# Second block of a two-block transformer kernel: one GpSimd add, one copy and one TensorE product change places

## The chip, the cores and the metric

The kernel runs on 1 core of one Trainium2 chip. The metric is the device time of one execution in microseconds (us). A core has five engines with instruction streams of their own, which meet only at semaphores: TensorE (PE) for matmuls and transposes, VectorE (DVE), ScalarE (ACT), GpSimd (POOL), and SyncE (SP), which here only issues DMA transfers. An instruction that waits holds up everything behind it on its engine.

## The reference

Two transformer blocks follow one another on 32 images of 56 x 56 pixels with 96 channels, all in fp32. The first is a shifted-window attention block with cosine attention (7 x 7 windows, 12 heads) and norms behind its branches. The change concerns the second (8 x 8 windows, 6 heads of 16, norms ahead of the branches), which is, cut to what matters:

```python
shortcut = x
xn = layernorm(x, g1, b1)
windows = window_partition(xn, 8)
q, k, v = windows @ w_qkv + b_qkv          # per head, q scaled by 1/sqrt(16)
attn = softmax(q @ k.T)
x = shortcut + (attn @ v) @ w_proj + b_proj
h = layernorm(x, g2, b2)
h = gelu(h @ w_fc1 + b_fc1)                # 96 -> 384
return x + h @ w_fc2 + b_fc2               # 384 -> 96
```

## The kernel before

The first block (`swin_block`) runs to its end and writes its result to a buffer in memory, `between_blocks`; then the second (`plain_block`) reads it. The second block works in 196 groups of 8 windows (512 tokens, four pairs of windows with 128 tokens each). It is one software pipeline over these groups. For each engine there is a function `body(g, phase)`, which lists what the engine does in turn `g`; a step called with offset `d` works on group `g + d`. So in turn `g` the scores of group `g` are made, while the input of `g + 3` is read, the first norm is done for `g + 2`, keys, queries and values for `g + 1`, the mix for `g - 1`, projection for `g - 2`, the first MLP product for `g - 3` and the second for `g - 4`. `run_groups` unrolls 36 turns into the body of a hardware loop, which goes round five times; some turns stand ahead of it and behind it. The order in `body` is written out by hand, and each step waits on the semaphores of what it reads and of what last used the buffer that it writes.

What the change touches:

- **TensorE.** Four PSUM banks matter. `turn` takes three transposes in a turn: the attention output (`turn_mixed`, L1253, group g-2), the second norm's output (`turn_x1`, L1321, g-3) and the first norm's (`turn_x`, L1313, g+2). Each waits until the one before has been copied out; `turn_x1` also waits for `x1_norm`. The dense products share two banks A and B by turns (`free` waits for the last reader): `keys`, `queries` and the `hidden` products (L1213 to L1215, three matmuls each, with operands split in a high and a low part), `values` (L1282), `project` (L1290), `output` (L1305). `scores` (L1233) waits for the keys spread by DMA. `mix` (L1245) multiplies the turned probabilities `probT` with `v_heads` and waits for both.
- **ScalarE.** `copy_turned` (L1363) copies turned probabilities to `probT`, `exponentials` (L1369) makes `prob`, `high_x1` (L1381) copies the turned second norm, `spread_values` (L1390) copies the values into one of the two buffers of `v_heads` and waits for the last `mix` that read that buffer (`mixed_made` of `g + d - 2`), `copy_x` (L1398) copies the turned first norm to `xT`, and `gelu` (L1375). Twice a turn it loads an activation table (L1408, L1415).
- **VectorE.** `shift` (L1441, L1443) takes a maximum and subtracts it; `copy_mixed` (L1519) copies the turned attention output to `mixedT`; `bias_k` (L1454) writes the keys `k_hat` and so frees bank A; `partial_x` (L1503) reads the input.
- **GpSimd.** `residual_x` (L1550) adds the bias row of the projection to the input and keeps it as `x_res`; `power_x1` and `norm_x1` (L1591 to L1603) make `x1_norm`, `power_x` and `norm_x` (L1556 to L1568) make `x_norm`; `residual_x1` (L1585); `high_x` and `low_x` (L1574, L1579) split `xT` for the keys and queries.
- **SyncE.** Its queue is served in order: in each turn four input loads for group n = g + 3 (L1174), which wait for `x_res` and `x_norm` of n - 2; two transfers that spread the keys of n - 2 (L1180), which wait for `k_hat`; and four stores of n - 8 (L1186), which wait for `x2`.

Of the kernel before, what the change touches and what calls it, by code (L numbers as in the profile page):

```python
# [36 lines left out]
ACT = mybir.ActivationFunctionType  # L37
# [83 lines left out]
def exists(group, groups):  # L121
    return not isinstance(group, int) or 0 <= group < groups
# [838 lines left out]
def plain_block(nc, cfg, src, dst, par, const, psum):  # L961
# [13 lines left out]
    with ctx:  # L975
# [5 lines left out]
        def upto(group, index=0, per=1):  # L981
            return count_for(group, index, per, groups)
# [173 lines left out]
        with nc.Block() as block:  # L1156
# [48 lines left out]
            def _(pe):  # L1205

                def body(g, phase):
# [9 lines left out]
                    def free(*uses):  # L1217
                        for name, d, *place in uses:
                            if exists(g + d, groups):
                                pe.wait_ge(did[name], upto(g + d, *place))  # L1220
                                break
# [15 lines left out]
                    def mix(d):  # L1237
                        if exists(g + d, groups):
                            pe.wait_ge(did['v_heads'], upto(g + d))
                            pe.wait_ge(did['probT'], upto(g + d, PAIRS - 1, PAIRS))  # L1240
                            pe.wait_ge(did['mixed'], upto(g + d - 1))
                            for p in range(PAIRS):
                                for hp in range(HP):
                                    for rows in range(0, TT, 32):
                                        last = nc.tensor.matmul(psO[rows:rows + 32, (p * HP + hp) * V:(p * HP + hp + 1) * V], probT[:, p, hp, rows:rows + 32], v_heads[:, parity(d), 2 * p + rows // HALF, hp, :], start=True, stop=True)  # L1245
                            last.then_inc(did['mixed_made'], 1)
# [28 lines left out]
                    def values(d, bank):  # L1275
                        if exists(g + d, groups):
                            pe.wait_ge(did['xT_whole'], upto(g + d))
                            for w in range(WINDOWS):
                                for odd in range(2):
                                    cols = w_qkv[:, 2 * DIM:3 * DIM].rearrange('c (h o d) -> c h o d', o=2, d=D)[:, :, odd, :]  # L1280
                                    out = psM[odd * HALF:odd * HALF + WIN, bank, w * HP * D:(w + 1) * HP * D]
                                    last = nc.tensor.matmul(out, xT[:, parity(d), w * WIN:(w + 1) * WIN], cols, start=True, stop=True)  # L1282
                            last.then_inc(did['v_made'], 1)
# [46 lines left out]
                    free(('hid', -4, 2, CHUNKS), ('x1', -3), ('q_hat', 0))  # L1330
                    queries(1, B)
                    turn_x1(-3)
                    mix(-1)
                    free(('k_hat', 1), ('hid', -4, 1, CHUNKS), ('x2', -5), ('v_heads', 0))
                    values(1, A)
                    free(('q_hat', 1), ('hid', -4, 2, CHUNKS), ('x1', -3))
                    project(-2, B)
                    free(('v_heads', 1), ('k_hat', 1), ('hid', -4, 1, CHUNKS), ('x2', -5))
# [13 lines left out]
            def _(act):  # L1352

                def body(g, phase):
# [22 lines left out]
                    def high_x1(d):  # L1377
                        if exists(g + d, groups):
                            act.wait_ge(did['x1_turned'], upto(g + d))
                            act.wait_ge(did['fc1_made'], upto(g + d - 1, CHUNKS - 1, CHUNKS))  # L1380
                            nc.scalar.activation(x1T_high[:, :], psT[0:DIM, 0:NT], ACT.Copy).then_inc(did['x1T'], 1)  # L1381

                    def spread_values(d, bank):
                        if exists(g + d, groups):
                            act.wait_ge(did['v_made'], upto(g + d))
                            act.wait_ge(did['mixed_made'], upto(g + d - 2))
                            for odd in range(2):
                                rows = slice(odd * HALF, odd * HALF + WIN)
                                made = psM[rows, bank, 0:WINDOWS * HP * D].rearrange('r (n d) -> r n d', d=D)
                                last = nc.scalar.activation(own_heads(parity(d), odd), made, ACT.Copy)  # L1390
                            last.then_inc(did['v_heads'], 1)
# [6 lines left out]
                            nc.scalar.activation(xT[0:DIM, parity(d), 0:NT], psT[0:DIM, 0:NT], ACT.Copy).then_inc(did['xT_whole'], 1)  # L1398

                    copy_turned(-1, 2)  # L1400
                    exponentials(0, 0)
                    copy_turned(-1, 3)
                    exponentials(0, 1)
# [15 lines left out]
            def _(dve):  # L1419

                def body(g, phase):

                    def parity(d):
                        return (phase + d) % 2
# [87 lines left out]
                                last = nc.vector.bn_aggr(moments[:, p, :], stats[:, p, :])  # L1512
                            last.then_inc(did['moments'], 1)

                    def copy_mixed(d):
                        if exists(g + d, groups):
                            dve.wait_ge(did['mixed_turned'], upto(g + d))
                            dve.wait_ge(did['proj_made'], upto(g + d - 2))
                            nc.vector.tensor_copy(mixedT[0:DIM, parity(d), :], psT[0:DIM, 0:NT]).then_inc(did['mixedT'], 1)  # L1519

                    shift(0, 0)
                    copy_mixed(-2)
                    shift(0, 1)
                    bias_k(1, A)
                    bias_q(1, B)
# [13 lines left out]
            def _(pool):  # L1539

                def body(g, phase):
# [54 lines left out]
                    def norm_x1(d):  # L1596
                        if exists(g + d, groups):
# [4 lines left out]
                            pool.wait_ge(did['rstd2'], upto(g + d))  # L1602
                            nc.gpsimd.tensor_tensor(x1_norm[:, :, :], x1_norm[:, :, :], bcast(rstd2[:, :], 2, DIM), ALU.mult).then_inc(did['x1_norm'], 1)  # L1603

                    power_x1(-3)
                    norm_x1(-3)
                    power_x(2)
                    norm_x(2)
                    residual_x(1)
                    residual_x1(-3)  # L1610
                    high_x(2)
                    low_x(2)
# [81 lines left out]
```

## Time and profile before

| | us |
|---|---|
| median of 3 runs | 7286.8 (7279.05 to 7288.39) |
| the profiled execution | 7294.14 |
| its span from the first to the last instruction | 7292.3 |
| TensorE busy | 6893.7 (95%) |
| ScalarE busy | 6132.2 (84%) |
| VectorE busy | 5951.8 (82%) |
| GpSimd busy | 5293.3 (73%) |

The second block begins at about 4480 us of the span. The busy times are sums over both blocks; an engine's idle time costs something only where TensorE, or whatever ends last, waits for it. The profile's lines name tiles without their numbers, so `x1_norm` is shown as `plain_x_norm` and `x1_res` as `plain_x_res`; the source line tells them apart. The mean granted clock of TensorE is 0.988 of its full speed.

### The profile page before, as it was taken

To read this page: it belongs to the slowest core of one execution; us is meant where nothing else is said; L and a number is where in the kernel's file an instruction comes from. 1 tells how busy PE (TensorE), PEld (TensorE's weight loads), DVE (VectorE), ACT (ScalarE), POOL (GpSimd) and SP (SyncE) were. 2 spreads that over 40 slices of the span, in tenths; PEclk is the share of its full clock that TensorE was granted. 3 is DMA by queue.
4 is the path that set the end of the run, shared out by engine and by line. 5 is a ranking of instruction groups with operands and counts; after the bars stand their busy time and mean duration, and the time that the engine had idled before them with its cause. 6 is when DMAs were issued, how large, how long until landed. Compare 5 with 4: busy or idle time off the path is not lost. (4 is left out here: it accounts for less than half of the span.)

```text
span 7292.3 us, 343768 instructions
## 1 busy us (share of the span) xinstructions
PE 6893.7 (95%) x127358; PEld 5365.7 (74%) x127358; DVE 5951.8 (82%) x12726; ACT 6132.2 (84%) x11052; POOL 5293.3 (73%) x5958
## 2 busy tenths in 40 slices
PE   6999999999999999999999995999999998999998
PEld 4777777777777777777777774777777777777777
DVE  5888888888888888888888884777777777777776
ACT  5999999999999999999999994777777777777777
POOL 3777777777777777777777775776676676776765
PEclk9999999999999999999999997999999999999999
DMA  0111111111111111111111111111111111111111
GB/s 21 29 30 30 30 30 30 29 29 30 30 29 30 30 29 31 29 28 31 30 30 30 29 28 26 44 46 45 43 45 46 45 46 43 45 46 45 46 45 40
DMA packets 367729, 254.62 MB, mean 35 GB/s; under 512 B 271816, under 2 KB 347336, under 8 KB 366152
## 3 DMA queue, kind: packets, MB, share of 16 engines
q1 hardware_dynamic: 366154, 233.04, 12.4%
q8 instruction: 1060, 17.37, 1.0%
q14 instruction: 515, 4.22, 0.2%
HBM read 78.64 MB, written 77.07 MB: 21 GB/s over the span
## 5 line engine op out<-in xcount | busy, mean ns | idle before, releaser
L880 POOL TENSOR_TENSOR swin_score<-swin_score,swin_top 113x588 f32<-113x588 f32 x1024 | 1204.3, 1176 | 740.6 <-DVE swin_top L752 740.1
L623 ACT ACTIVATE swin_probT<-swin_ps_probs 128x339 f32<-128x339 f32 x2048 | 924.6, 451 | 196.9 <-PE swin_ps_probs L480 176.9
L480 PE MATMUL swin_ps_probs<-swin_ident,swin_prob 113*128 113x113 f32 x6144 | 991.6, 270 | 7.1 <-ACT swin_probT L623 7.1
L480 PEld LDWEIGHTS swin_ps_probs<-swin_ident,swin_prob 113*128 113x128 f32 x6144 | 668.1, 141 | 354.8 <-issue 321.3
L747 DVE TENSOR_TENSOR swin_score<-swin_ps_scores,swin_bias_tab 113x588 f32<-113x588 f32 x1024 | 777.6, 759 | 173.5 <-PE swin_ps_scores L470 172.3
L752 DVE TENSOR_REDUCE swin_top<-swin_score 113x12 f32<-113x588 f32 x1024 | 769.2, 751 | 0.2
L1574 POOL TENSOR_TENSOR plain_xT_high<-plain_xT,plain_one 96x512 fp32r<-96x512 f32 x196 | 203.5, 1038 | 765.0 <-ACT plain_xT L1398 765.0
L629 ACT ACTIVATE swin_prob<-swin_score 113x588 f32<-113x588 f32 x1024 | 719.2, 702 | 5.8 <-POOL swin_score L880 2.9
L783 DVE SCALAR_TENSOR_TENSOR swin_x<-swin_y,swin_y_rstd,swin_x_res 98x96 f32<-98x96 f32 x1024 | 604.1, 647 | 0.8 <-POOL swin_y_rstd L898 0.7
L1441 DVE TENSOR_REDUCE plain_top<-plain_ps_scores 128x6 f32<-128x384 f32 x784 | 429.9, 548 | 192.8 <-PE plain_ps_scores L1233 192.8
L494 PEld LDWEIGHTS swin_ps_mixed<-swin_probT,swin_v_heads 128*32 128x32 f32 x24576 | 422.4, 109 | 223.8 <-issue 145.8
L470 PE MATMUL swin_ps_scores<-swin_k_heads,swin_q_hat 32*64 32x196 f32 (+1 forms) x12288 | 577.7, 347 | 4.8 <-DVE swin_score L747 4.8
L563 PE MATMUL swin_ps_dense<-swin_w_fc,swin_hid 128*98 128x96 f32 x6144 | 575.9, 250 | 1.2 <-ACT swin_hid L700 1.2
L494 PE MATMUL swin_ps_mixed<-swin_probT,swin_v_heads 128*32 128x49 f32 x24576 | 563.0, 210 | 3.0 <-DVE swin_mixedT L760 1.3
L563 PEld LDWEIGHTS swin_ps_dense<-swin_w_fc,swin_hid 128*98 128x98 f32 x6144 | 557.9, 167 | 1.5 <-ACT swin_hid L700 1.5
L1305 PE MATMUL plain_ps_dense<-plain_w_fc,plain_hid 128*64 128x96 f32 x9408 | 446.0, 252 | 71.5 <-ACT plain_v_heads L1390 70.2
L1305 PEld LDWEIGHTS plain_ps_dense<-plain_w_fc,plain_hid 128*64 128x64 f32 x9408 | 409.6, 140 | 105.9 <-ACT plain_v_heads L1390 102.7
L1369 ACT ACTIVATE plain_prob<-plain_score 128x384 f32<-128x384 f32 x784 | 389.0, 520 | 109.0 <-DVE plain_score L1443 102.3
L1363 ACT ACTIVATE plain_probT<-plain_ps_probs 128x384 f32<-128x384 f32 x784 | 383.3, 489 | 112.8 <-PE plain_ps_probs L1262 99.5
L886 POOL TENSOR_TENSOR swin_x_res<-swin_x_in,swin_res_row 98x384 f32<-98x384 f32 x256 | 256.4, 1001 | 290.7 <-DVE swin_x L783 235.2
L1375 ACT ACTIVATE plain_hid<-plain_ps_dense,plain_b_fc 128x512 f32<-128x512 f32 x588 | 404.5, 688 | 71.0 <-PE plain_ps_dense L1215 51.7
L1443 DVE TENSOR_TENSOR plain_score<-plain_ps_scores,plain_top 128x384 f32<-128x384 f32 x784 | 437.1, 558 | 26.9
(191 smaller groups left out, 20517.7 us busy)
## 6 DMA issues: line engine op xcount, KB each, us to landing
swin_k_heads<-swin_k_hat SPq DMA_DIRECT2D x1024, 36.8 KB
plain_x_in<-between_blocks SPq DMA_DIRECT2D x784, 48.0 KB, 2.3
plain_k_heads<-plain_k_hat SPq DMA_DIRECT2D x392, 96.0 KB, 2.1
out_dram<-plain_x SPq DMA_DIRECT2D x784, 48.0 KB
swin_x_in<-in_x SPq DMA_DIRECT2D x224, 136.5 KB
between_blocks<-swin_x SPq DMA_DIRECT2D x224, 136.5 KB
swin_x_in<-in_x SPq DMA_DIRECT2D x224, 19.5 KB
between_blocks<-swin_x SPq DMA_DIRECT2D x224, 19.5 KB
```

The costliest lines, as they stand in the source:

```text
L470: last = nc.tensor.matmul(psS[half * HALF:half * HALF + rows, band, 0:BC], q_hat[part, parity(d), w * WIN:w * WIN + rows], k_heads[part, p ...
L480: last = nc.tensor.transpose(psP[:, n * QT:(n + 1) * QT], prob[0:QT, p, 2 * hp:2 * hp + 2, :].rearrange('p h k -> p (h k)'), ident[0:QT, 0 ...
L494: last = nc.tensor.matmul(psO[32 * band:32 * band + 32, first:first + WIN], v_heads[:, (phase + d) % 4, 2 * p + half, band, n, :], probT[: ...
L563: last = nc.tensor.matmul(psM[0:TT, bank, p * DIM:(p + 1) * DIM], hid[:, c, p * TT:(p + 1) * TT], w_fc2[:, c, :], start=c == 0, stop=c == ...
L623: nc.scalar.activation(to, psP[:, 0:3 * QT], ACT.Copy).then_inc(did['probT'], 1)
L629: nc.scalar.activation(prob[0:QT, p, :, 0:WIN], score[0:QT, p % 2, :].rearrange('p (h k) -> p h k', k=WIN), ACT.Exp).then_inc(did['prob'], 1)
L747: nc.vector.tensor_tensor(score[0:QT, p % 2, :].rearrange('p (b n) -> p b n', b=BANDS), psS[0:QT, :, 0:BC], kind, ALU.add).then_inc(did['s ...
L752: nc.vector.tensor_reduce(top[0:QT, p % 2, :], score[0:QT, p % 2, :].rearrange('p (h k) -> p h k', k=WIN), AX.X, ALU.max).then_inc(did['to ...
L783: last = nc.vector.scalar_tensor_tensor(x1[:, p, :], y[:, p, :], y_rstd[:, p:p + 1], x_res[:, (phase + d) % 4, p, :], ALU.mult, ALU.add)
L880: nc.gpsimd.tensor_tensor(view, view, bcast(top[0:QT, p % 2, :], 2, WIN), ALU.subtract).then_inc(did['shifted'], 1)
L1305: last = nc.tensor.matmul(psM[rows:rows + HALF, bank, p * DIM:(p + 1) * DIM], hid[:, c, p * TT + rows:p * TT + rows + HALF], w_fc2[:, c, : ...
L1443: nc.vector.tensor_tensor(shifted, from_psum, bcast(greatest, 3, WIN), ALU.subtract).then_inc(did['shifted'], 1)
```

## The change

Three steps of the second block change places; nothing is computed otherwise.

1. On GpSimd `residual_x(1)` moves from behind `norm_x(2)` to the head of the turn, ahead of `power_x1(-3)`.
2. `copy_mixed(-2)` moves from VectorE, where it stood between the first and the second `shift`, to ScalarE, between `copy_turned(-1, 2)` and `exponentials(0, 0)`, as an `ACT.Copy` of the same 96 x 512 elements. It waits for the same two semaphores.
3. On TensorE `values(1, A)` moves ahead of `mix(-1)`, together with the wait for bank A (`free`).

```diff
@@ TensorE
                     turn_x1(-3)
-                    mix(-1)
                     free(('k_hat', 1), ('hid', -4, 1, CHUNKS), ('x2', -5), ('v_heads', 0))
                     values(1, A)
+                    mix(-1)
                     free(('q_hat', 1), ('hid', -4, 2, CHUNKS), ('x1', -3))
                     project(-2, B)
@@ ScalarE
+                    def copy_mixed(d):
+                        if exists(g + d, groups):
+                            act.wait_ge(did['mixed_turned'], upto(g + d))
+                            act.wait_ge(did['proj_made'], upto(g + d - 2))
+                            nc.scalar.activation(mixedT[0:DIM, parity(d), :], psT[0:DIM, 0:NT], ACT.Copy).then_inc(did['mixedT'], 1)
+
...
                     copy_turned(-1, 2)
+                    copy_mixed(-2)
                     exponentials(0, 0)
                     copy_turned(-1, 3)
@@ VectorE
-                    def copy_mixed(d):
-                        if exists(g + d, groups):
-                            dve.wait_ge(did['mixed_turned'], upto(g + d))
-                            dve.wait_ge(did['proj_made'], upto(g + d - 2))
-                            nc.vector.tensor_copy(mixedT[0:DIM, parity(d), :], psT[0:DIM, 0:NT]).then_inc(did['mixedT'], 1)
-
                     shift(0, 0)
-                    copy_mixed(-2)
                     shift(0, 1)
@@ GpSimd
+                    residual_x(1)
                     power_x1(-3)
                     norm_x1(-3)
                     power_x(2)
                     norm_x(2)
-                    residual_x(1)
                     residual_x1(-3)
                     high_x(2)
                     low_x(2)
```

GpSimd, from the low part of one turn to the residual add of x1 in the next; first before the change:

```order
L1579 TENSOR_TENSOR plain_xT_low<-plain_xT,plain_xT_high 96x512
L1591 TENSOR_TENSOR plain_var_eps2<-plain_moments2,plain_epsilon 128x4
L1594 TENSOR_TENSOR plain_rstd2<-plain_var_eps2,plain_half_power 128x4
L1600 TENSOR_TENSOR plain_x1_norm<-plain_x1,plain_moments2 128x384
L1603 TENSOR_TENSOR plain_x1_norm<-plain_x1_norm,plain_rstd2 128x384
L1554 REGISTER_ALU
L1556 TENSOR_TENSOR plain_var_eps<-plain_moments,plain_epsilon 128x4
L1559 TENSOR_TENSOR plain_rstd<-plain_var_eps,plain_half_power 128x4
L1565 TENSOR_TENSOR plain_x_norm<-plain_x_in,plain_moments 128x384
L1568 TENSOR_TENSOR plain_x_norm<-plain_x_norm,plain_rstd 128x384
L1548 ISA
L1550 TENSOR_TENSOR plain_x_res<-plain_x_in,plain_res_row1 128x384
```

The same place with the change:

```order
L1579 TENSOR_TENSOR plain_xT_low<-plain_xT,plain_xT_high 96x512
L1548 ISA
L1550 TENSOR_TENSOR plain_x_res<-plain_x_in,plain_res_row1 128x384
L1591 TENSOR_TENSOR plain_var_eps2<-plain_moments2,plain_epsilon 128x4
L1594 TENSOR_TENSOR plain_rstd2<-plain_var_eps2,plain_half_power 128x4
L1600 TENSOR_TENSOR plain_x1_norm<-plain_x1,plain_moments2 128x384
L1603 TENSOR_TENSOR plain_x1_norm<-plain_x1_norm,plain_rstd2 128x384
```

`x_res` is now made right behind the low part and ahead of the four instructions of the second norm, which all stand one instruction later; an `ISA` row is the wait that belongs to it.

TensorE, from the transpose of `x1_norm` to that of `x_norm`, before:

```order
L1321 MATMUL plain_ps_turn<-plain_ident,plain_x1_norm 96x128 x4
L1245 MATMUL plain_ps_mixed<-plain_v_heads,plain_probT 32x34 x48
L1282 MATMUL plain_ps_dense<-plain_w_qkv,plain_xT 64x48 x16
L1290 MATMUL plain_ps_dense<-plain_w_proj,plain_mixedT 64x96 x8
L1305 MATMUL plain_ps_dense<-plain_w_fc2,plain_hid 64x96 x24
L1310 REGISTER_ALU
L1313 MATMUL plain_ps_turn<-plain_ident,plain_x_norm 96x128 x4
```

And with the change:

```order
L1321 MATMUL plain_ps_turn<-plain_ident,plain_x1_norm 96x128 x4
L1282 MATMUL plain_ps_dense<-plain_w_qkv,plain_xT 64x48 x16
L1245 MATMUL plain_ps_mixed<-plain_v_heads,plain_probT 32x34 x48
L1290 MATMUL plain_ps_dense<-plain_w_proj,plain_mixedT 64x96 x8
L1305 MATMUL plain_ps_dense<-plain_w_fc2,plain_hid 64x96 x24
L1310 REGISTER_ALU
L1313 MATMUL plain_ps_turn<-plain_ident,plain_x_norm 96x128 x4
```

Values (L1282) and mix (L1245) have changed places, and all else stands where it stood.

ScalarE, from the table load at a turn's end to the values' copy, with the change (before, the row L1387 isn't there and L1396 is L1390):

```order
L1422 ACT_TABLE_LOAD
L1363 ACTIVATE plain_probT<-plain_ps_probs 128x384
L1387 ACTIVATE plain_mixedT<-plain_ps_turn 96x512
L1367 ISA
L1369 ACTIVATE plain_prob<-plain_score 128x384
L1363 ACTIVATE plain_probT<-plain_ps_probs 128x384
L1367 REGISTER_ALU
L1369 ACTIVATE plain_prob<-plain_score 128x384
L1381 ACTIVATE plain_x1T_high<-plain_ps_turn 96x512
L1396 ACTIVATE plain_v_heads<-plain_ps_dense 64x24x16 x2
```

The copy of the turned attention output comes second, and what is behind it moves one place down.

## Rows read from the trace of the kernel before

**Rows 1.** Windows: a stretch's engines' busy us (instructions), granted clock, DMA share, GB/s.
```profile
5000.00:6000.00 1000.00, 908.39 (x19621) 739.58 (x19618) 748.13 (x2258) 737.73 (x1198) 693.27 (x845) 0.99 0.18 45
```

**Rows 2.** Waits from 5000 to 7000 us: who waited for whom, us, times, longest.
```profile
PE plain_ps_dense L1305 <- ACT plain_v_heads L1390: 51.6, 123, 0.8
PE plain_ps_scores L1233 <- DMA plain_k_heads<-plain_k_hat: 48.9, 88, 1.7
...
PE plain_ps_dense L1282 <- issue: 28.6, 28, 1.8
```

**Rows 3.** Timeline, TensorE, one turn: start us, us, engine, line, operation [idle before].
```profile
6008.67 0.64 PE L1313 MATMUL plain_ps_turn<-plain_ident,plain_x_norm 128*96 128x128 f32 x4
...
6016.18 0.60 PE L1321 MATMUL plain_ps_turn<-plain_ident,plain_x_norm 128*96 128x128 f32 x4
6016.71 1.03 PE L1245 MATMUL plain_ps_mixed<-plain_v_heads,plain_probT 128*32 128x34 f32 x96
6017.73 1.14 PE L1282 MATMUL plain_ps_dense<-plain_w_qkv,plain_xT 128*64 128x48 f32 x32
6018.67 0.88 PE L1290 MATMUL plain_ps_dense<-plain_w_proj,plain_mixedT 96*64 96x96 f32 x16
6019.95 2.20 PE L1305 MATMUL plain_ps_dense<-plain_w_fc,plain_hid 128*64 128x96 f32 x48 [0.41 <-ACT plain_v_heads L1390]
6022.08 0.64 PE L1313 MATMUL plain_ps_turn<-plain_ident,plain_x_norm 128*96 128x128 f32 x4
...
6026.65 1.12 PE L1233 MATMUL plain_ps_scores<-plain_k_heads,plain_q_hat 32*64 32x128 f32 x48 [0.78 <-DMA plain_k_heads<-plain_k_hat]
```

**Rows 4.** Timeline, SyncE's queue, the same turn.
```profile
6019.76 3.62 SPq L1174 DMA_DIRECT2D plain_x_in<-between_blocks  x4
6023.53 1.48 SPq L1180 DMA_DIRECT2D plain_k_heads<-plain_k_hat  x2
```

**Rows 5.** Timeline, ScalarE's copy of xT and GpSimd, the same turn.
```profile
6009.35 0.59 ACT L1398 ACTIVATE plain_xT<-plain_ps_turn 96x512 f32<-96x512 f32 x1 [0.60 <-PE plain_ps_turn L1313]
...
6011.14 1.29 POOL L1579 TENSOR_TENSOR plain_xT_low<-plain_xT,plain_xT_high 96x512 fp32r<-96x512 f32 x1
...
6014.56 0.83 POOL L1603 TENSOR_TENSOR plain_x_norm<-plain_x_norm,plain_rstd 128x384 f32<-128x384 f32 x1
...
6018.30 1.00 POOL L1550 TENSOR_TENSOR plain_x_res<-plain_x_in,plain_res_row 128x384 f32<-128x384 f32 x1
6019.27 0.99 POOL L1585 TENSOR_TENSOR plain_x_res<-plain_x,plain_row_fc 128x384 f32<-128x384 f32 x1
```

**Rows 6.** Timeline, TensorE: first and last of the turns between 5000 and 5990 us.
```profile
5000.66 0.64 PE L1313 MATMUL plain_ps_turn<-plain_ident,plain_x_norm 128*96 128x128 f32 x4
...
5008.62 0.60 PE L1321 MATMUL plain_ps_turn<-plain_ident,plain_x_norm 128*96 128x128 f32 x4
...
5980.46 0.64 PE L1313 MATMUL plain_ps_turn<-plain_ident,plain_x_norm 128*96 128x128 f32 x4
...
5988.30 0.60 PE L1321 MATMUL plain_ps_turn<-plain_ident,plain_x_norm 128*96 128x128 f32 x4
```

**Rows 7.** Timeline, ScalarE's values copy and two VectorE copies, the turn of rows 3.
```profile
6014.66 0.68 DVE L1519 COPY plain_mixedT<-plain_ps_turn 96x512 f32<-96x512 f32 x1
...
6016.31 0.74 DVE L1454 TENSOR_SCALAR plain_k_hat<-plain_ps_dense,plain_b_qk 96x512 f32<-96x512 f32 x1
...
6018.90 0.99 ACT L1390 ACTIVATE plain_v_heads<-plain_ps_dense 64x384 f32<-64x384 f32 x2 [1.47 <-PE plain_ps_dense L1282]
```

**Rows 8.** Timeline at the block's two ends: GpSimd's last pass and TensorE's transpose.
```profile
4476.41 0.83 POOL L1568 TENSOR_TENSOR plain_x_norm<-plain_x_norm,plain_rstd 128x384 f32<-128x384 f32 x1
...
4477.29 1.09 PE L1313 MATMUL plain_ps_turn<-plain_ident,plain_x_norm 128*96 128x128 f32 x4 [9.39 <-POOL plain_x_norm L1568]
...
7268.02 0.83 POOL L1603 TENSOR_TENSOR plain_x_norm<-plain_x_norm,plain_rstd 128x384 f32<-128x384 f32 x1
...
7269.10 0.61 PE L1321 MATMUL plain_ps_turn<-plain_ident,plain_x_norm 128*96 128x128 f32 x4 [1.43 <-POOL plain_x_norm L1603]
```

## The prediction, made before the changed kernel ran

> **What bounds the kernel now.** The change touches only the second block, so I read a steady stretch of it by windows: in 1000 us TensorE is busy for 908 us, the other three engines for 693 to 748 us [rows 1]. TensorE sets the pace and idles for about 9%. A turn of the loop (one group of 512 tokens) takes (5980.46 - 5000.66) / 69 = 14.20 us on the mean of 69 turns [rows 6]; [rows 3] show one in detail. The list of waits says what ends TensorE's idle time [rows 2]: ScalarE's copy of the values, 51.6 us over some 141 turns in 2000 us (0.37 us each); the DMA that spreads the keys, 48.9 us in 88 of them (0.35 us a turn); and, with nothing to wait for but "issue", 28.6 us in 28 turns inside the values.
>
> I cut the turn in two at the two transposes through which GpSimd's work comes in and goes out. **Stretch A** runs from the transpose of the second block norm's input (`turn_x1`, L1321) to the transpose of the first (`turn_x`, L1313): mix, values, projection, second MLP product. **Stretch B** runs from `turn_x` to the next `turn_x1`: the hidden products, scores, keys, queries. In the profile A is 6022.08 - 6016.18 = 5.90 us (5.86 in most turns), and B, where nothing waits for the DMA, is 6016.18 - 6008.67 = 7.51 us [rows 3]. Over the 68 turns of 1000 us without a loop end, from 5008.62 - 5000.66 = 7.96 to 5988.30 - 5980.46 = 7.84 us [rows 6], B is 7.84 us on the mean, because scores wait for the keys in most of them.
>
> **GpSimd's residual row first: what it frees.** Why are the keys late? SyncE's queue loads the input three groups ahead, then spreads the keys; the load waits until the residual add L1550 has read the old input. That add ends at 6018.30 + 1.00 = 6019.30; the four loads start at 6019.76 and take 3.62 us; only then come the keys at 6023.53, and scores, which could have started 0.78 us sooner, start at 6026.65 [rows 3 to 5]. The keys themselves were ready at 6016.31 + 0.74 = 6017.05 [rows 7]. With the add ahead of the norm of x1, it ends right behind `xT_low` (11.14 + 1.29 = 6012.43 in this turn [rows 5]) at about 6013.4: the loads start 5.9 us sooner, and the spread follows the loads by about 6018, so its data are there some 5 us before scores ask. SyncE's own work in a turn, 3.62 us of loads, 1.48 of spreading and as many stores as loads, stays below 10 us [rows 4]. The DMA wait goes entirely. That is what the edit buys, and by itself it would take B from 7.84 to 7.51 us.
>
> **What it costs.** The add now stands in a chain that leads back to TensorE: `turn_x`, ScalarE's copy xT, GpSimd's high and low parts, then the variance, power and two passes of the norm of x1, then `turn_x1`. From 6008.67 to the end of the second pass at 14.56 + 0.83 = 6015.39 the chain takes 6.72 us [rows 3, 5], and `turn_x1` starts at 6016.18: it has 0.79 us to spare. The add takes 19.27 - 18.30 = 0.97 us from its start to that of the next instruction [rows 5]. It makes the chain 7.69 us, and to it comes the time from GpSimd's end to TensorE's first product where TensorE really waits. The running loop never shows that. At the block's ends it is seen: 4477.29 - 4477.24 = 0.05 us for `turn_x`, and 7269.10 - 7268.85 = 0.25 us for `turn_x1` itself [rows 8]. These are the bounds; the first has another set of waits ahead of it, the second stands where the pipeline runs dry, so I take their middle, 0.15. B becomes 6.72 + 0.97 + 0.15 = 7.84 us: as long as now. **The wait for the keys is paid out again as a wait of `turn_x1` for GpSimd**, between 7.74 (0.10 us gained) and 7.94 us (0.10 lost).
>
> The 0.97 us is a distance between starts, where the row's own duration reads 1.00 us. The Trainium skill, "Perfetto Trace Analysis", section "GPSIMD Engine Instruction", advises to time GpSimd by start-to-start spacing and to distrust the reported span; by the span the sum would be 0.03 us a turn, 6 us in all, worse for the change.
>
> **Values ahead of the mix.** TensorE's work is the same; two neighbours change places. The wait behind them does not go: `spread_values` on ScalarE waits for the values and also for the last mix that read the same one of its two buffers, and this is the mix it changes places with. So its start moves from the end of the values to the end of the mix, at the same place in the row. Only the tail differs: values end at 17.73 + 1.14 = 6018.87, 0.20 us after the projection started (18.67); the mix ends at 16.71 + 1.03 = 6017.74, 0.01 us after its successor started (17.73) [rows 3]. With the mix last, ScalarE may start up to 0.19 us sooner, and since the second MLP product waits 0.41 us for it [rows 3], A shrinks by as much. How closely the mix follows the values no row shows, so the gain lies between 0 and 0.19 us; I take 0.10. The values now want their bank, freed by the copy of the keys, one mix sooner, at about 6016.7; that copy ended at 6017.05 [rows 7], which would be late, but it loses the copy ahead of it (below) and comes at about 6016.4. Covered, by 0.3 us in the new rhythm, where `turn_x1` and all behind it stand no sooner against scores than now.
>
> **The mixed copy on ScalarE.** VectorE loses 0.68 us [rows 7]; it is idle for a quarter of the time, so this pays only by the keys' copy coming 0.6 us sooner, which the values use. ScalarE gains a copy of the size of xT's, 0.59 us [rows 5]. It goes ahead of the first exponentials; what follows up to the copy of x1's high part moves by up to 0.6 us, and then ScalarE is idle for 1.47 us before the values' copy [rows 7]. `turn_x1` waits for this copy too (they share a bank), but VectorE could start its copy at 6014.66 [rows 7], ScalarE by my estimate comes to it some 0.3 us later and is done by about 6015.6, and `turn_x1` starts at 6016.18. Price nothing; without that cover it would be at most 0.6 us a turn.
>
> **The sum.** Of 196 turns about 185 are steady (five loop ends, where TensorE stands for over 3 us for "issue", and the edges are left out). B: 0.00; A: -0.10 us. 185 x 0.10 = 18 us less: the profiled execution's 7294 us become 7276, and the median of 7286.8, 7 us below it, becomes **7268 us**. The bounds: B 0.10 and A 0.19 better give -54 us (7233), B 0.10 worse and A 0 give +19 us (7305).
>
> **The rivals.**
> (1) *Even*: the mix, last, ends no sooner than values did. TensorE's start times fix the total of the two, and a start of 32-column weights right behind 64-column ones may cost the 0.1 us. Then 7287 us.
> (2) *Slower: `turn_x1` is the new bound and later than the old.* This decides from a chain of 7.84 us on, so from a hand-over of 0.15 us; with the 0.25 us of the very same pair at the block's end, and nothing from the tail, it is 0.10 x 185 = 19 us more, 7305 us. For it speaks that the row is of this instruction; against it, that ScalarE's end to TensorE's start in the running loop (19.89 to 19.95) is 0.06 us [rows 3, 7].
> (3) *Slower by instruction supply.* The pauses inside the values cost 28.6 / 141 = 0.20 us a turn [rows 2]. They fall some 5 us after scores, where SyncE's queue now rests until the loads start; afterwards spread and stores fall there. Twice the pauses would be 0.20 x 185 = 37 us: 7305 with the forecast's gain, 7324 without.
> (4) *Much faster*: the extra 0.97 us is hidden by something I don't see and `turn_x1` doesn't wait. B 7.51, A 5.76: 0.43 x 185 = 80 us, 7207. Against it stand the 0.79 us to spare, which are less than 0.97.
> (5) *The change does nothing it says*: scores still wait for the keys and `turn_x1` for GpSimd. Nothing in SyncE's order supports it, 7330 us.
>
> **How the numbers follow.** Forecast 0.46, (1) 0.27, (2) 0.12, (3) 0.08, (4) 0.05, (5) 0.02. A measurement here can tell about 0.2%, 14.6 us, from no change, so the forecast's own spread leaves a part of it within and a part of (1) lies beyond on either side: faster 0.49, same 0.31, slower 0.20. The range leaves out (4), (5) and the worst of (3): 7236 to 7308.
>
> **What would show it.** In the new profile the DMA wait of scores is gone and the loads start about 1 us after scores; GpSimd's x_norm (second pass) appears as what TensorE's L1321 waits for, 0.1 to 0.4 us in nearly every turn; the values' copy still holds up the second MLP product, for 0.2 to 0.4 us. The hand-over can be read there directly. Wrong would be: no wait of `turn_x1` (then rival 4), a wait of the values for the keys' copy, or pauses for "issue" that have grown.

## The result and the profile after

The changed kernel takes 7331.0 us (median of 4 runs, 7322.09 to 7336.5), the kernel before beside it 7282.9 us: ratio 1.0065, 95% interval [1.0053, 1.0078]. It is 48 us slower where 18 us faster was forecast, and above the range. The profiled execution took 7322.09 us, 28 us more than the one of before.

The same views as before, now of the changed kernel. Lines from L1381 on have moved: the values' copy is L1396, the copy of the mixed output L1387, `copy_x` L1404. First the windows (answers [rows 1]):

```profile
5000.00:6000.00 1000.00, 923.19 (x19504) 725.26 (x19500) 698.03 (x2164) 747.83 (x1255) 683.96 (x836) 1.00 0.18 45
```

TensorE is now recorded as busier than before (923 against 908 us) while it gets through less. The waits from 5000 to 7000 us, some 139 turns (answers [rows 2]):

```profile
PEld plain_ps_dense L1305 <- ACT plain_v_heads L1396: 88.2, 124, 0.9
PE plain_ps_dense L1305 <- ACT plain_v_heads L1396: 65.0, 124, 0.7
PEld plain_ps_turn L1321 <- POOL plain_x_norm L1603: 64.7, 135, 0.6
...
PE plain_ps_mixed L1245 <- issue: 21.0, 18, 1.5
...
PE plain_ps_scores L1233 <- issue: 12.6, 4, 3.3
```

Scores no longer wait for a DMA at all. `turn_x1` (L1321) waits for GpSimd in 135 of the turns, and the wait of the second MLP product for ScalarE has grown from 51.6 to 65.0 us. One undisturbed turn on TensorE, ScalarE's values copy among it (timeline: start, duration; answers [rows 3, 7]):

```profile
6024.14 0.64 PE L1313 MATMUL plain_ps_turn<-plain_ident,plain_x_norm 128*96 128x128 f32 x4
...
6027.88 1.11 PE L1233 MATMUL plain_ps_scores<-plain_k_heads,plain_q_hat 32*64 32x128 f32 x48
...
6031.86 0.64 PE L1321 MATMUL plain_ps_turn<-plain_ident,plain_x_norm 128*96 128x128 f32 x4
6032.43 1.14 PE L1282 MATMUL plain_ps_dense<-plain_w_qkv,plain_xT 128*64 128x48 f32 x32
6033.50 1.10 PE L1245 MATMUL plain_ps_mixed<-plain_v_heads,plain_probT 128*32 128x34 f32 x96
6034.52 0.88 PE L1290 MATMUL plain_ps_dense<-plain_w_proj,plain_mixedT 96*64 96x96 f32 x16
...
6034.95 0.99 ACT L1396 ACTIVATE plain_v_heads<-plain_ps_dense 64x384 f32<-64x384 f32 x2 [1.82 <-PE plain_ps_mixed L1245]
6035.99 2.20 PE L1305 MATMUL plain_ps_dense<-plain_w_fc,plain_hid 128*64 128x96 f32 x48 [0.59 <-ACT plain_v_heads L1396]
6038.12 0.64 PE L1313 MATMUL plain_ps_turn<-plain_ident,plain_x_norm 128*96 128x128 f32 x4
```

GpSimd and SyncE's queue in the same turn (answers [rows 4, 5]):

```profile
6026.61 1.28 POOL L1579 TENSOR_TENSOR plain_xT_low<-plain_xT,plain_xT_high 96x512 fp32r<-96x512 f32 x1
6027.85 0.99 POOL L1550 TENSOR_TENSOR plain_x_res<-plain_x_in,plain_res_row 128x384 f32<-128x384 f32 x1
6028.81 0.20 POOL L1591 TENSOR_TENSOR plain_var_eps<-plain_moments,plain_epsilon 128x4 f32<-128x4 f32 x1
...
6030.98 0.82 POOL L1603 TENSOR_TENSOR plain_x_norm<-plain_x_norm,plain_rstd 128x384 f32<-128x384 f32 x1
...
6029.30 3.62 SPq L1174 DMA_DIRECT2D plain_x_in<-between_blocks  x4
6033.07 1.24 SPq L1180 DMA_DIRECT2D plain_k_heads<-plain_k_hat  x2
```

Stretch B is 6031.86 - 6024.14 = 7.72 us, stretch A 6038.12 - 6031.86 = 6.26 us. B became shorter than it was on the mean (7.84), and A, 5.86 in most turns of before, became longer by 0.4 us. **All of the loss is in A.** The table has each kernel's stretches from 5000 to 6000 us (66 to 72 turns without a loop end). "Undisturbed" is the median over the turns; the mean has the pauses for "issue" in it. Projection, values' copy and product are the starts of L1290, of ScalarE's copy of the values and of L1305 after the start of `turn_x1`, as medians; the kernels e1 to e12 are the experiments below. In e4 and e8 the turns fall into two groups, so that their median is no undisturbed turn: 28 of 70 turns of e4 take 5.6 us or less (most often 5.51), and 34 of 72 of e8 (most often 5.36).

| kernel | B mean | A undisturbed | A mean | projection | values' copy | product L1305 | time, us | ratio to before [95%] |
|---|---|---|---|---|---|---|---|---|
| before | 7.84 | 5.86 | 6.21 | 2.47 | 2.68 | 3.73 | 7281 to 7290 | 1 |
| the change | 7.72 | 6.29 | 6.50 | 2.69 | 3.09 | 4.15 | 7331.0 | 1.0065 [1.0053, 1.0078] |
| e1 mix first again | 7.73 | 6.06 | 6.32 | 2.66 | 2.88 | 3.93 | 7303.1 | 1.0021 [1.0011, 1.0031] |
| e2 values first only | 7.68 | 6.48 | 6.52 | 3.02 | 3.19 | 4.30 | 7325.4 | 1.0053 [1.0036, 1.0070] |
| e3 add between the norms | 7.54 | 6.09 | 6.22 | 2.57 | 2.91 | 3.95 | 7249.3 | 0.9947 [0.9931, 0.9964] |
| e4 four value buffers | 7.73 | 5.78 | 6.02 | 2.70 | 1.76 | 3.43 | 7236.4 | 0.9929 [0.9913, 0.9946] |
| e5 wait ahead of queries | 8.52 | 6.00 | 6.11 | 2.61 | 2.83 | 3.87 | 7408.5 | 1.0167 [1.0142, 1.0191] |
| e6 copy on ScalarE only | 7.82 | 5.86 | 6.22 | 2.47 | 2.68 | 3.73 | 7291.7 | 1.0003 [0.9993, 1.0013] |
| e7 e3 with mix first | 7.53 | 5.86 | 6.11 | 2.47 | 2.68 | 3.73 | 7235.7 | 0.9935 [0.9908, 0.9961] |
| e8 e3 and e4 together | 7.55 | 5.70 | 5.81 | 2.56 | 1.72 | 3.27 | 7167.2 | 0.9835 [0.9812, 0.9859] |
| e9 e7 with a gate | 7.86 | 6.06 | 6.23 | 2.66 | 2.88 | 3.93 | 7308.0 | 1.0036 [1.0025, 1.0048] |
| e11 e8 with mix first | 7.55 | 5.86 | 6.08 | 2.47 | 2.68 | 3.73 | 7232.2 | 0.9928 [0.9911, 0.9945] |
| e12 add first only | 7.72 | 6.05 | 6.29 | 2.65 | 2.87 | 3.92 | 7288.9 | 1.0013 [1.0003, 1.0023] |

### The profile page after: what moved, and what is told of

It reads as the page before. It is cut to its first block and busy times, and to the rows that moved or that the text cites. A ratio compares the mean times of both kernels' runs of the same rounds, so it can differ in the third digit from the quotient of the medians.

```text
span 7320.3 us, 343765 instructions
## 1 busy us (share of the span) xinstructions
PE 6967.7 (95%) x127358; PEld 5352.3 (73%) x127358; DVE 5827.5 (80%) x12530; ACT 6183.8 (84%) x11248; POOL 5286.5 (72%) x5958
## 5 line engine op out<-in xcount | busy, mean ns | idle before, releaser
L1305 PE MATMUL plain_ps_dense<-plain_w_fc,plain_hid 128*64 128x96 f32 x9408 | 441.9, 249 | 93.5 <-ACT plain_v_heads L1396 88.4
L1396 ACT ACTIVATE plain_v_heads<-plain_ps_dense 64x384 f32<-64x384 f32 x392 | 192.1, 490 | 380.2 <-PE plain_ps_mixed L1245 368.8
L1305 PEld LDWEIGHTS plain_ps_dense<-plain_w_fc,plain_hid 128*64 128x64 f32 x9408 | 403.4, 138 | 129.6 <-ACT plain_v_heads L1396 120.3
L1262 PEld LDWEIGHTS plain_ps_probs<-plain_ident,plain_prob 128*128 128x128 f32 x2352 | 262.6, 142 | 279.4 <-issue 252.6
L1262 PE MATMUL plain_ps_probs<-plain_ident,plain_prob 128*128 128x128 f32 x2352 | 412.1, 284 | 57.4 <-ACT plain_probT L1363 54.2
```

The costliest lines, as they stand in the source:

```text
L1262: last = nc.tensor.transpose(psP[:, hp * QT:(hp + 1) * QT], prob[0:QT, p, 2 * hp:2 * hp + 2, :].rearrange('p h k -> p (h k)'), ident[0:QT, ...
L1305: last = nc.tensor.matmul(psM[rows:rows + HALF, bank, p * DIM:(p + 1) * DIM], hid[:, c, p * TT + rows:p * TT + rows + HALF], w_fc2[:, c, : ...
```

## The experiments

The first four take the change apart. **e1** undoes the exchange of values and mix.

```diff
                     turn_x1(-3)
+                    mix(-1)
                     free(('k_hat', 1), ('hid', -4, 1, CHUNKS), ('x2', -5), ('v_heads', 0))
                     values(1, A)
-                    mix(-1)
```

> The changed kernel with one part undone: the mix stands ahead of the values again; GpSimd's add stays first and ScalarE keeps the copy. Stretch A is from turn_x1 (L1321) to turn_x (L1313), stretch B from there to the next turn_x1. Theory S (the exchange of values and mix lengthened A, by 0.4 us in an undisturbed turn, 0.29 on the mean; the GpSimd chain sets B to 7.72): A goes back to 5.86 (mean 6.2), B stays 7.72, so 0.12 us x 185 = 22 us below the kernel before, about 7261 us. Rival C (ScalarE's additional copy, or the new place of loads and stores, lengthened A): A stays 6.3 and the time stays near 7331 us.

7303.1 us. A fell by 0.23 us, so the exchange costs that much, but it stayed 0.20 us above 5.86, which neither theory had expected. In a turn of e1 (timeline, TensorE):

```profile
5510.11 0.64 PE L1321 MATMUL plain_ps_turn<-plain_ident,plain_x_norm 128*96 128x128 f32 x4
5510.69 1.20 PE L1245 MATMUL plain_ps_mixed<-plain_v_heads,plain_probT 128*32 128x34 f32 x96
...
5511.81 1.14 PE L1282 MATMUL plain_ps_dense<-plain_w_qkv,plain_xT 128*64 128x48 f32 x32
5512.78 0.85 PE L1290 MATMUL plain_ps_dense<-plain_w_proj,plain_mixedT 96*64 96x96 f32 x16
```

The 96 small products of the mix take 1.12 us to the start of the values, where they took 1.02 in [rows 3] and 0.97 in most turns of before, and the projection starts 2.67 us behind `turn_x1` instead of 2.49. The order is that of before; what is different is that TensorE has just waited. The trace product by product (medians over the turns of e1 and of e7, which below is the same order without the wait) shows where the 0.20 us go: 0.04 us to the transposes, whose first weight load starts with its product instead of 0.22 us ahead of it, and about 0.15 us to a stop near the end of the mix, between the 88th and the last of its 96 products. In between the products start at the same pace as without a wait.

**e2** makes only the exchange, in the kernel before.

```diff
-                    mix(-1)
                     free(('k_hat', 1), ('hid', -4, 1, CHUNKS), ('x2', -5), ('v_heads', 0))
                     values(1, A)
+                    mix(-1)
```

> The kernel before with values ahead of the mix and nothing else. Theory S: A 6.2 to 6.3 undisturbed (mean 6.5); the longer turn gives the late keys more time, so their wait in B shrinks and B falls from 7.84 to about 7.6; sum +0.05 to +0.15 us a turn, 7290 to 7310 us. Rival C: A stays 5.86 and the time 7283 us.

7325.4 us, above the expected span. A new wait shows in its list for 5000 to 6000 us:

```profile
PE plain_ps_dense L1282 <- DVE plain_k_hat L1454: 27.8, 68, 0.5
PE plain_ps_dense L1305 <- ACT plain_v_heads L1390: 23.9, 65, 1.2
...
PE plain_ps_scores L1233 <- DMA plain_k_heads<-plain_k_hat: 11.9, 25, 1.1
```

With the copy of the mixed output still ahead of it on VectorE, the keys' copy comes 0.41 us too late for the values in nearly every turn. In the change that wait is absent: the copy ends 0.48 us ahead of the values' start (median). So the move to ScalarE is what the exchange needs, as the prediction had it. The keys' DMA wait shrank as theory S said, from 24.4 us in the same window of before to 11.9 us; that the longer turn gives the keys more time is the theory's reading of it.

**e3** is the change with the add one step lower.

```diff
-                    residual_x(1)
                     power_x1(-3)
                     norm_x1(-3)
+                    residual_x(1)
                     power_x(2)
                     norm_x(2)
```

> The changed kernel with GpSimd's residual add moved from the head of the turn to between the norm of x1 and the norm of x. Theory G (the add stands in the chain that releases turn_x1): the chain is 6.72 us again, turn_x1 no longer waits for GpSimd, B falls from 7.72 to 7.51, and the loads, 3 us later than in the changed kernel, still bring the keys in time; 0.2 x 185 = 37 us less, about 7294 us. Rival M (turn_x1 is held by ScalarE's copy of the mixed output, which shares its bank, or by the keys again): B stays 7.7 or more and the time 7331 us.

7249.3 us, 82 us below the change; 37 had been expected. B fell as theory G said, to 7.54 us. A fell too, from 6.29 to 6.09 and on the mean from 6.50 to 6.22. Again, where `turn_x1` doesn't wait, A is 0.20 us shorter. A turn of e3:

```profile
5505.82 0.60 PE L1321 MATMUL plain_ps_turn<-plain_ident,plain_x_norm 128*96 128x128 f32 x4
5506.35 1.14 PE L1282 MATMUL plain_ps_dense<-plain_w_qkv,plain_xT 128*64 128x48 f32 x32
...
5507.42 1.04 PE L1245 MATMUL plain_ps_mixed<-plain_v_heads,plain_probT 128*32 128x34 f32 x96
5508.38 0.88 PE L1290 MATMUL plain_ps_dense<-plain_w_proj,plain_mixedT 96*64 96x96 f32 x16
5508.72 0.99 ACT L1396 ACTIVATE plain_v_heads<-plain_ps_dense 64x384 f32<-64x384 f32 x2 [1.67 <-PE plain_ps_mixed L1245]
```

The mix's recorded end is 5507.42 + 1.04 = 5508.46, yet ScalarE, which waits for it alone, starts at 5508.72, 0.26 us later. With values last it started 0.03 us behind their recorded end [rows 3, 7]. Since the ends of matmuls are modelled, ScalarE's start is the better witness.

The 0.26 us don't belong to the order alone. In e3 ScalarE starts 0.24 to 0.29 us behind the mix's recorded end in 52 of 72 turns and 0.10 us behind it in 17; in the change it is 0.30 to 0.37 us in 45 of 69 turns and 0.10 us in 22. In e2, where the values had waited for the keys' copy, the same mix follows the same values at the same pace, and it is 0.10 us in 68 of 69 turns:

```profile
5509.21 1.04 PE L1245 MATMUL plain_ps_mixed<-plain_v_heads,plain_probT 128*32 128x34 f32 x96
5510.35 0.99 ACT L1390 ACTIVATE plain_v_heads<-plain_ps_dense 64x384 f32<-64x384 f32 x2 [1.88 <-PE plain_ps_mixed L1245]
```

What makes the difference of 0.17 us no row shows.

**e4** gives the spread values four buffers.

```diff
-        v_heads = sb('v_heads', [128, 2, WINDOWS, HP, V])
+        v_heads = sb('v_heads', [128, 4, WINDOWS, HP, V])
...
-                            act.wait_ge(did['mixed_made'], upto(g + d - 2))
+                            act.wait_ge(did['mixed_made'], upto(g + d - 4))
...
-                                last = nc.scalar.activation(own_heads(parity(d), odd), made, ACT.Copy)
+                                last = nc.scalar.activation(own_heads((phase + d) % 4, odd), made, ACT.Copy)
```

> The changed kernel with four buffers for the spread values instead of two, so that ScalarE's copy of the values doesn't wait for the mix. Theory W (of the longer A, the larger part is ScalarE waiting for the end of the mix): the copy runs beside the mix, the second MLP product starts right behind the projection, A falls from 6.29 to about 5.7, so 0.6 x 185 = 110 us less, about 7220 us. Rival P (the longer A is TensorE's own: values and mix run slower in this order): A falls by 0.2 us or less, to 7295 us or more.

7236.4 us: theory W, with A down by 0.51 us (0.48 on the mean) and 95 us in all. ScalarE copies beside the mix, and the product follows the projection. P has a part in it too: the projection still starts at 2.70, 0.23 us later than before, for both reasons that the next square separates.

So two causes of 0.2 us each had to be kept apart. **e7** takes the exchange out of e3 (one move as in e1), which completes a square of exchange and wait:

> GpSimd's add between the two norms, copy on ScalarE, mix ahead of the values: e3 with the exchange undone. Theory S+L: no wait at turn_x1, so A is 5.86 undisturbed (mean 6.2), B 7.5; 0.32 x 185 = 59 us below the kernel before, about 7225 us, and some 25 us below e3 (7249). If the exchange costs nothing where TensorE doesn't wait, it is at e3's 7249 us.

| A undisturbed (mean), us | mix first | values first |
|---|---|---|
| `turn_x1` doesn't wait | 5.86 (6.11), e7 | 6.09 (6.22), e3 |
| `turn_x1` waits for GpSimd | 6.06 (6.32), e1 | 6.29 (6.50), the change |

In an undisturbed turn each costs the same with and without the other: 0.23 us for the exchange and 0.20 us for the wait. On the mean it is 0.11 and 0.18 us for the exchange, 0.21 and 0.28 us for the wait. In time e7 is 7235.7 against 7249.3 us for e3, 14 us, on intervals that overlap; with the wait, e1 and the change are 28 us apart on intervals that don't.

The exchange's 0.23 us can be taken apart. In e7 the projection starts 0.05 us behind the start of the last product of the values; in e3 the mix, in the same place, starts 0.15 us behind it. What follows the mix starts 0.12 us behind its last product in both. Values and mix themselves take the same time in both orders. So the projection comes 0.10 us later, and the recorded end of the mix in e3 (2.64 us after the start of `turn_x1`, median) is that of the values in e7 (2.64): by the records, nothing gained and nothing lost. The rest is the hand-over to ScalarE, 0.26 against 0.05 us.

Is it the wait itself, or what came with it: loads and stores that lie elsewhere, or GpSimd at work? **e9** answers that. It is e7, where TensorE doesn't wait, with a gate directly ahead of `turn_x1` on something already in the program; **e5** and **e10** start from e1 and put TensorE's wait for `x1_norm` further ahead.

```diff
# e9
+                    hold_for('k_hat', 1)
                     turn_x1(-3)
# e5
+                    hold_for_norm(-3)
                     queries(1, B)
                     turn_x1(-3)
# e10
+                    hold_for('x1_norm', -3)
                     keys(1, A)
```

> e7 (add between the norms, mix first: TensorE doesn't wait at turn_x1, A 5.86) with one artificial wait on TensorE directly ahead of turn_x1, for VectorE's copy of the keys, which ends 0.28 us after turn_x1's present start. GpSimd, transfers and ScalarE keep their order and places. Theory L (a wait there costs more than its length, since the short instructions of mix and values then run without a lead): B grows from 7.53 to 7.85 to 7.95 us, and A from 5.86 to about 6.05 undisturbed; +0.5 to 0.6 us a turn, about 7335 us. Rival T (A is longer in e1 through the transfers' new places): B grows as much, A stays 5.86; about 7300 us.

B grew by 0.33 us to 7.86 and A from 5.86 to 6.06, with the transfers' order unchanged: theory L's sizes, and rival T falls. The first rows of one such turn (the gate's code puts `turn_x1` at L1325 instead of L1321):

```profile
5512.11 0.64 PE L1325 MATMUL plain_ps_turn<-plain_ident,plain_x_norm 128*96 128x128 f32 x4 [0.17 <-DVE plain_k_hat L1466]
5512.68 1.20 PE L1245 MATMUL plain_ps_mixed<-plain_v_heads,plain_probT 128*32 128x34 f32 x96
5513.81 1.14 PE L1282 MATMUL plain_ps_dense<-plain_w_qkv,plain_xT 128*64 128x48 f32 x32
5514.78 0.85 PE L1290 MATMUL plain_ps_dense<-plain_w_proj,plain_mixedT 96*64 96x96 f32 x16
```

Their distances are e1's to 0.02 us. The stop is there too, earlier: between the 72nd and the 76th product of the mix in nearly every turn. The time, 7308.0 us, is 72 us above e7 and 27 below what was expected: on the mean A grew only by 0.12 us, because the pauses for "issue" in it are 0.17 us a turn instead of 0.25. Why they are shorter is open; in e1, which waits too, they are 0.26.

> e1 (mix first, add first, copy on ScalarE) with one wait more on TensorE: it waits for x1_norm already ahead of the queries, so that the three long query products stand between the wait and turn_x1. Theory L (lead: where TensorE waits directly ahead of the many short instructions of mix and values, it has none of them at hand, and they run slower behind the wait; long products in between give the lead back): stretch B grows by the queries, from 7.73 to about 8.4 us, and A falls from 6.06 (e1) back to 5.86 in an undisturbed turn; in all +0.5 us a turn, about 7390 us. Rival T (A is longer in e1 because transfers or ScalarE's copy fall beside it): A stays 6.06.

A is 6.00 us undisturbed, between the two predictions (5.86 and 6.06), with 5.86 in the fastest turns; 7408.5 us. The queries, one long product in three instructions, give 0.06 of the 0.20 us back: the 0.04 us of the transposes and the stop in 12 of 68 turns. By itself this run decides nothing.

> e1 with TensorE waiting for x1_norm already ahead of the keys, so that two long products and a transpose of probabilities stand between the wait and turn_x1 (in e5 it was one long product). Theory L: A back at 5.86 undisturbed, B about 9.5 us, some 7600 us. Rival T: A stays at 6.0.

A single execution, 7827.6 us. A is 6.5 us in the median, but TensorE's clock is no longer the same. Its granted clock in the stretch (windows, seventh figure, where before has 0.99 and the change 1.00) is

```profile
5000.00:5500.00 500.00, 418.51 (x8228) 333.49 (x8230) 298.97 (x907) 319.75 (x530) 293.00 (x359) 0.90 0.15 38
```

so that a part of every turn runs at the lower of its two levels (1.2 instead of 2.4 GHz), and the median of A can't be compared. In 10 of the 59 turns, though, the trace shows the upper level through the whole of A, and in 8 of these A is 5.95 to 5.98 us: 0.10 below e1, more than e5 gave back. Wait further ahead, A shorter (6.06, 6.00, 5.95) fits theory L and not rival T; the full return to 5.86 that L expected isn't there.

**e6** and **e12** make the other two parts alone: the copy on ScalarE, and the add at the head.

> The kernel before with the copy of the mixed output on ScalarE and nothing else. All theories on values and add expect no change: B 7.84, A 5.86 (mean 6.2), 7275 to 7292 us. If the copy itself costs, A or B grows by up to 0.2 us and the time is above 7300 us.

7291.7 us, ratio 1.0003, A and B those of before. The copy's move by itself costs and gains nothing.

> The kernel before with GpSimd's add at the head of the turn and nothing else (VectorE keeps the copy, mix first). Theory G+L: as e1, B 7.73, A 6.06, 7295 to 7310 us: the keys' wait is gone and nothing is gained. If ScalarE's copy mattered, it differs from e1 (7303) by more than 15 us.

7288.9 us, ratio 1.0013 [1.0003, 1.0023]: B 7.72, A 6.05, as expected but for the time, which is 6 us below the span given. These are e1's stretches, with the copy on VectorE instead of ScalarE. The add first frees the keys and wins 0.12 us in B, and a wait at `turn_x1` loses 0.08 us of mean A. By the means that is 7 us less, and by the medians of the times 8 us more (7288.9 against 7281.0 beside it): the row "before" is read from one execution, 7294.14 us, which lies above the median of its kernel, and a difference of this size isn't settled.

**e8** combines e3 and e4, and **e11** is e8 with the mix first.

> e3 and e4 together: add between the norms, copy on ScalarE, values first, four buffers for the values. Theory: no wait at turn_x1 (B 7.54) and none for the values' copy (A 5.6 undisturbed, mean 5.85); 13.4 instead of 14.05 us a turn, 0.65 x 185 = 120 us less, about 7165 us. If the two gains share a cause, it is not below 7215 us.

> e8 with the mix ahead of the values again: four buffers, add between the norms, copy on ScalarE. Theory: the values' copy then waits for the values' end as before, so the second MLP product waits 0.41 us again, A is 5.86 undisturbed and the time e7's 7235 us; the four buffers pay only together with values first. If values first has no merit of its own, it is e8's 7167 us or less.

e8: 7167.2 us, ratio 0.9835 [0.9812, 0.9859], 123 us below the kernel before beside it (7290.3) and 164 below the change, and the best of all kernels here. e11: 7232.2 us, e7 within 4 us. Values first is worth 65 us, but only once ScalarE's copy doesn't wait for the mix; the four buffers alone are worth nothing. A turn of e8:

```profile
5508.21 0.60 PE L1321 MATMUL plain_ps_turn<-plain_ident,plain_x_norm 128*96 128x128 f32 x4
5508.74 1.14 PE L1282 MATMUL plain_ps_dense<-plain_w_qkv,plain_xT 128*64 128x48 f32 x32
...
5509.81 1.03 PE L1245 MATMUL plain_ps_mixed<-plain_v_heads,plain_probT 128*32 128x34 f32 x96
5509.92 0.99 ACT L1396 ACTIVATE plain_v_heads<-plain_ps_dense 64x384 f32<-64x384 f32 x2 [0.48 <-PE plain_ps_dense L1282]
5510.77 0.88 PE L1290 MATMUL plain_ps_dense<-plain_w_proj,plain_mixedT 96*64 96x96 f32 x16
5511.48 2.33 PE L1305 MATMUL plain_ps_dense<-plain_w_fc,plain_hid 128*64 128x96 f32 x48
```

ScalarE's copy runs from 5509.92 to 5510.91, wholly beside mix and projection, and L1305 has no wait.

## Why the prediction was wrong

The time came out 63 us above the forecast. Two steps of the prediction failed, both in stretch A: the exchange of values and mix, priced as a gain, is a loss; and a wait was moved at its length. Stretch B came out better than forecast.

**The freed keys: right.** The loads start 6029.30 - 6027.88 = 1.42 us behind scores, and no row has scores waiting for a DMA.

**The chain through GpSimd: right, its hand-over over-sized.** From `turn_x` to the end of the second pass it takes 6030.98 + 0.82 - 6024.14 = 7.66 us (7.69 forecast), and the add 28.81 - 27.85 = 0.96 us from start to start. The hand-over is 6031.86 - 6031.80 = 0.06 us, the lower bound [rows 8] and not the middle of 0.15. B became 7.72 instead of 7.84 us: 0.12 us a turn better than forecast. The Trainium skill ("Perfetto Trace Analysis", section "GPSIMD Engine Instruction") advises to time GpSimd by start-to-start spacing. The trace agrees: the chain of 7.66 us is nearer to the sum by spacing (7.69) than to that by the add's reported span (7.72).

**Values ahead of the mix: the step that failed.** The prediction said that TensorE's work is the same and that ScalarE may start up to 0.19 us sooner, by the recorded ends of mix and values; it took 0.10 us. The runs show the opposite sign. Without any wait at `turn_x1` (e3 against e7) the projection starts 0.10 us later, ScalarE 0.23 us later, and the product behind it 0.22 us later: 0.33 us away from the forecast. Two things were wrong in it. The order does change TensorE's own time, by the 0.10 us that rival 1 named, and these alone take back the forecast's gain. And the hand-over from mix to ScalarE is not that from values to ScalarE: 0.26 us behind the recorded end in most turns of e3 instead of 0.05. It could be seen only where ScalarE really waits for the mix, which no row of before shows, and the bound on that side was set at zero without a row that excluded a loss. Why the hand-over is so long there, when it is 0.10 us in e2, stays open.

**A wait taken at its length: a term that was missing.** The prediction exchanged the keys' wait for a wait of `turn_x1` at par. e9 shows that a wait directly ahead of `turn_x1` and the mix costs 0.20 us more than its length in an undisturbed turn, 0.12 us on the mean. The wait for the keys stood ahead of scores, and there it had no such price: in before it is 3.60 us from the start of scores to `turn_x1` in the 44 turns that waited and 3.79 in the 27 that didn't (medians).

**The sum.** B -0.12, A +0.29 (6.21 to 6.50): +0.17 us a turn, x 185 = 31 us, where the two profiled executions differ by 28. The forecast had 0.00 and -0.10. Between medians the loss is 48 us. The other 20 us are those between executions: the profiled one of before (7294.14) is 11 us above the median of its kernel, that of the change (7322.09) is the shortest of four and 9 us below. Two small things in the prediction's own sums: the ends of its range, 7236 and 7308, are 3 us above the bounds that it had worked out (7233 and 7305), and the 7330 us of rival 5 have no working.

**Cover and copy: right.** The keys' copy ended in time for the values (e2 shows the 0.41 us that it costs otherwise), and the copy on ScalarE is free (e6).

**The rivals.** Rival 1, that the mix ends no sooner than values did because 32-column weights right behind 64-column ones start 0.1 us later, is right in its records: both ends are at 2.64 us, and the 0.10 us lie between values and mix (whether the width of the weights is what causes it no run separates). It doesn't give the time, since the hand-over and the wait come on top. Rival 2, slower, had the side, not the mechanism: its chain was to be over 7.84 us, and it is 7.72. Rival 3, more pauses for "issue", is refuted: mean less undisturbed A is 0.21 us, 0.35 before. Rivals 4 and 5 fall with the waits themselves: `turn_x1` does wait, and scores don't. None had the size of the loss.

## What to carry to other kernels

When two steps on the busiest engine change places, look at who waits for both: here the copy behind them needed the buffer that the second one frees, and the exchange paid only with more buffers (e8 against e11, 65 us), and lost without (the change against e1, 28 us). A wait that is moved isn't moved at par: ahead of scores it cost no more than its length, ahead of `turn_x1` and the mix 0.20 us a turn more, so measure what runs behind the new place. And of a step put first on an engine, ask for the place at which it is early enough: four instructions lower, the same add freed the keys as well and left the chain alone (e3, 82 us).

## What the runs showed of the hardware

- Right behind a wait, TensorE needs longer for the same transposes, mix and values: 2.66 us from `turn_x1` to the projection instead of 2.47 (e1 and e9 against before and e7). The loss isn't spread over the products: it is 0.04 us at the transposes and a stop of some 0.15 us late in the mix, behind its 88th product (e1) or at its 72nd to 76th (e9); in e7 only one of 72 turns has one. With values first it is 0.12 us to the projection (2.69 against 2.57). That TensorE's instruction stream has no lead behind a wait fits the stop and the part that comes back when the wait stands further ahead (A 6.00 in e5, 5.95 in e10's turns at the upper clock, against 6.06), but not that part's size. So the cost is shown, its mechanism only argued.
- Behind the values' last product, the projection starts after 0.05 us (e7) and the mix after 0.15 us (e3).
- How long behind a matmul's recorded end a waiting ScalarE starts isn't one number: 0.05 us behind the values in all 72 turns of e7, 0.10 us behind the mix in 68 of 69 turns of e2, 0.26 us in most of e3 and 0.34 us in most of the change. Whether the products run later than recorded, or their completion is signalled later, no row tells.
- GpSimd's end to TensorE's start was 0.06 us in the running loop; the 0.25 us of the last turns [rows 8] doesn't hold for it.
- In e10 TensorE stands for about 2 us behind the new wait in a turn of 17 us, and its granted clock is 0.90 on the mean of 500 us, with a part of each turn at the lower level; in e5 it stands for 0.76 us in 14.6 us, and the clock is 0.99.
